# Reciprocals between differences and log ratios, and two scalar operations ahead of two sums, in the middle stage of a fused attention and MLP kernel

**Trace summary.** How to read it: one execution, slowest core, us unless ns; L and a number is a source line. 1 busy time by engine, 2 the same in 40 slices (tenths; PEclk the granted TensorE clock), 3 DMA queues, 4 the chain that set the end, 5 groups by cost and what they waited for, 6 DMA issues and landing times.

```text
span 254.7 us, 6046 instructions
## 1 busy us (share of the span) xinstructions
PE 210.6 (83%) x1777; PEld 179.9 (71%) x1777; DVE 222.1 (87%) x842; ACT 216.8 (85%) x781; POOL 191.7 (75%) x255
## 2 busy tenths in 40 slices
PE   2686585987499888887899999999999999998621
PEld 1664463776387666666699999988998999987610
DVE  1899999998899999999535889999999999999983
ACT  4599999998999999989997889988888777876673
POOL 2476656768899999994887696969789688666773
PEclk9999999799989999999999999999999999999955
DMA  4677555540000000000318199797988999887614
GB/s 134 190 206 192 164 151 155 164 111 17 3 3 3 0 3 0 4 3 1 44 15 93 21 104 129 104 148 118 138 129 121 134 138 118 130 129 114 99 42 124
DMA packets 50816, 23.52 MB, mean 92 GB/s; under 512 B 9312, under 2 KB 50656, under 8 KB 50784
## 3 DMA queue, kind: packets, MB, share of 16 engines
q0 software_dynamic: 15856, 7.87, 27.9%
q1 hardware_dynamic: 34496, 15.08, 21.8%
q10 hardware_dynamic: 432, 0.20, 0.4%
HBM read 9.37 MB, written 4.19 MB: 53 GB/s over the span
## 4 chain that ended last, share of the span: by engine, by line
POOL 30%; DVE 23%; issue 11%; PE 6%; ACT 4%; DVEq 0%; POOLq 0%; ACTq 0%
POOL F L426 6%; POOL xrstd L468 5%; POOL orstd L461 4%; POOL F L482 3%; DVE q_c L878 3%; DVE LN_c L888 3%; PE bank L1094 3%; DVE F L915 3%; POOL q_c L389 3%; DVE F L938 2%; DVE xstat L949 2%; POOL LN_c L413 2%; DVE LN_c L958 2%; POOL E_c L401 2%; DVE F L943 2%
## 5 line engine op out<-in xcount | busy, mean ns | idle before, releaser
L1094 PEld LDWEIGHTS bank<-W2T,TQK 128*128 128x128 f32 x512 | 62.9, 191 | 4.7 <-ACT TQK L579 1.2
L1094 PE MATMUL bank<-W2T,TQK 128*128 128x128 f32 x512 | 64.6, 278 | 1.1 <-ACT TQK L579 1.1
L579 ACT ACTIVATE TQK<-bank,b1c 128x512 f32<-128x512 f32 (+1 forms) x68 | 42.9, 663 | 4.9 <-PE bank L1087 4.4
L468 POOL TENSOR_TENSOR xrstd<-xvar,pow_c 128x4 f32<-128x4 f32 (+1 forms) x17 | 18.6, 1093 | 20.2 <-DVE xvar L783 20.2
L376 POOL TENSOR_TENSOR xrstd<-xvar,pow_c 128x4 f32<-128x4 f32 x16 | 16.8, 1053 | 22.0 <-DVE xvar L783 22.0
L1085 PE MATMUL bank<-hTh,W1h 128*128 128x512 f32 (+1 forms) x68 | 30.1, 442 | 0.8 <-DVE hTl L868 0.8
L426 POOL DMA_DIRECT2D F<-rows x17 | 26.0, 1529 | 3.7 <-DVE E_c L863 3.7
L1086 PE MATMUL bank<-hTl,W1h 128*128 128x512 f32 (+1 forms) x68 | 26.0, 382 | 0.0
L1087 PE MATMUL bank<-hTh,W1l 128*128 128x512 f32 (+1 forms) x68 | 25.8, 380 | 0.0
L1043 PE MATMUL bank<-WdT,vT_c 128*128 128x128 f32 x128 | 20.6, 310 | 4.2 <-ACT vT_c L546 3.4
L1043 PEld LDWEIGHTS bank<-WdT,vT_c 128*128 128x128 f32 x128 | 17.9, 216 | 7.0 <-ACT vT_c L546 6.9
(11 more groups left out here) (134 smaller groups left out, 669.0 us busy)
## 6 DMA issues: line engine op xcount, KB each, us to landing
F<-rows POOLq DMA_DIRECT2D x29, 256.0 KB, 4.7
LN_c<-in_ctx_dram SPq DMA_DIRECT2D x16, 256.0 KB, 2.9
X<-in_x_dram SPq DMA_DIRECT2D x16, 256.0 KB, 3.2
out_dram<-F SPq DMA_DIRECT2D x15, 256.0 KB, 2.4
LN_c<-in_L_xattn_W_dram SPq DMA_DIRECT2D x1, 256.0 KB, 3.6
lT_c<-in_L_xattn_W_dram SPq DMA_DIRECT2D x1, 256.0 KB, 3.4
F<-rows POOLq DMA_DIRECT2D x2, 128.0 KB, 4.8
out_dram<-F SPq DMA_DIRECT2D x2, 128.0 KB, 1.8
```

The costliest lines, as they stand in the source:

```text
L468: pool.tensor_tensor(buf(xrstd, x1, G), buf(xvar, x1, G), pow_c[:, 0:x1.g], ALU.pow).then_inc(x1_rstd, 1)
L579: act.activation(hid(m, j), m1_bank(m, j), ACT.Gelu, bias=b1c[:, j:j + 1]).then_inc(gelu_ready, 1)
L1094: last = pe.matmul(M2_B[m.buf][:, i * D:(i + 1) * D], hid(m, j)[:, i * D:(i + 1) * D], W2T[:, j * D:(j + 1) * D], start=(j == 0 and i == 0 ...
```

**Timings so far.**

- median of 3 runs: 256.37 us (255.97 to 257.3)
- the profiled execution: 256.61 us, span 254.7 us
- busy share of the span: VectorE 87%, ScalarE 85%, TensorE 83%, GpSimd 75%
- 80 to 110 us (stage two): VectorE busy: 29.70 of 30 us
- one steady step, from the start of VectorE's differences to the next: 98.37 to 101.83 us
- GpSimd in this step: k parts / q scaled / difference / log shifted / log ratio: 1.01 / 0.60 / 0.51 / 0.64 / 0.46 us
- GpSimd's difference, VectorE's differences (start and time): 101.98 + 0.51, 101.83 + 1.18 us
- ScalarE's idle time in a step, before it takes the transposed log ratios: 0.31 us
- 80 to 110 us: GpSimd, ScalarE, TensorE busy: 27.71, 27.63, 25.87 of 30 us

**Reference program.**

```python
# x, ctx: (128, 64, 128) float32; q = layernorm(x), k = v = ctx
q_prob, k_prob = prob(q), prob(ctx)    # tanh(.)*0.499 + 0.5, over its row sum
log_ratio = log(q_prob) - log(k_prob)
sid = einsum('bnd,bmd->bnm', q_prob - k_prob, log_ratio)
attn_feat = softmax(-sid / sqrt(D)) @ v
f = (v - attn_feat) @ W_diff.T + b_diff + q
o = layernorm(gelu(layernorm(f) @ W1.T + b1) @ W2.T + b2 + f)
x = x + o
x = x + float16(fp8(layernorm(x))) @ float16(fp8(weight)).T + bias
```

**Change tried.** On VectorE the reciprocals of the softmax sums of piece n - 2 stand between the differences and the log ratios of piece n, for pieces 2 to 12; for the others they stay directly ahead of the update of F. On GpSimd, from piece 1 on, the scaling of the fourth tile's q part and the shift of its logarithm come one after the other, and then the sum and the difference that read them. Piece 0 keeps its order.

```diff
--- before.py
+++ after.py
@@ -390,31 +390,46 @@
                                               per_tile(SHIFT, k, i), ALU.mult, ALU.add)
                 last.then_inc(kpart, 1)
 
+            def q_scaled(k, i):
+                pool.wait_ge(kpart, k.n + 1)
+                pool.tensor_scalar(qpart_c, all_tile(TQ, k, i), per_tile(GAINQ, k, i), None,
+                                   ALU.mult).then_inc(qpart, 1)
+
+            def difference(k, i):
+                pool.wait_ge(qpart, k.n + 1)
+                pool.tensor_tensor(tile(diff_c, k, i), qpart_c, tile(diff_c, k, i),
+                                   ALU.add).then_inc(diff_pool, 1)
+
+            def log_shifted(k, i):
+                pool.wait_ge(ln_ready, k.n + 1)
+                if is_piece(k, 0):
+                    pool.wait_ge(lratio, 1)
+                if is_piece(k, LRATIOS):
+                    pool.wait_ge(lratio, 2)
+                pool.tensor_scalar(ln_tile(0, k, i), ln_tile(0, k, i), per_tile(LRATIO, k, i), None,
+                                   ALU.add).then_inc(lnq_pool, 1)
+
+            def log_ratio(k, i):
+                pool.wait_ge(lnq_pool, k.n + 1)
+                pool.tensor_tensor(ln_tile(1, k, i), ln_tile(0, k, i), ln_tile(1, k, i),
+                                   ALU.subtract).then_inc(lr_pool, 1)
+
             def phase2(at):
                 k = at(0)
                 if k.live:
                     if k.n > 1:
                         kparts(k)
-                    if k.g == G:
-                        i = G - 1
-                        pool.wait_ge(kpart, k.n + 1)
-                        pool.tensor_scalar(qpart_c, all_tile(TQ, k, i), per_tile(GAINQ, k, i), None,
-                                           ALU.mult).then_inc(qpart, 1)
-                        pool.wait_ge(qpart, k.n + 1)
-                        pool.tensor_tensor(tile(diff_c, k, i), qpart_c, tile(diff_c, k, i),
-                                           ALU.add).then_inc(diff_pool, 1)
-                        if is_piece(k, 0):
-                            kparts(pairs[1])
-                        pool.wait_ge(ln_ready, k.n + 1)
-                        if is_piece(k, 0):
-                            pool.wait_ge(lratio, 1)
-                        if is_piece(k, LRATIOS):
-                            pool.wait_ge(lratio, 2)
-                        pool.tensor_scalar(ln_tile(0, k, i), ln_tile(0, k, i), per_tile(LRATIO, k, i), None,
-                                           ALU.add).then_inc(lnq_pool, 1)
-                        pool.wait_ge(lnq_pool, k.n + 1)
-                        pool.tensor_tensor(ln_tile(1, k, i), ln_tile(0, k, i), ln_tile(1, k, i),
-                                           ALU.subtract).then_inc(lr_pool, 1)
+                    if is_piece(k, 0):
+                        q_scaled(k, G - 1)
+                        difference(k, G - 1)
+                        kparts(pairs[1])
+                        log_shifted(k, G - 1)
+                        log_ratio(k, G - 1)
+                    elif k.g == G:
+                        q_scaled(k, G - 1)
+                        log_shifted(k, G - 1)
+                        difference(k, G - 1)
+                        log_ratio(k, G - 1)
                 if is_piece(k, NA - 2):
                     add_to_x(chunks[NC - 1])
 
@@ -868,6 +883,17 @@
                 dve.tensor_tensor(buf(hTl, h), HT_B[:, 0:h.g * D], buf(hTh, h).bitcast(F32),
                                   ALU.subtract).then_inc(lo_ready, 1)
 
+            def in_course(k):
+                return k.live and 2 <= k.n < NA - 4
+
+            def inverses(k):
+                dve.wait_ge(ep_ps, k.n + 1)
+                for i in range(0, k.g, 2):
+                    o = k.buf * G + i
+                    last = dve.reciprocal(nrden[:, o:o + 2],
+                                          ep_bank(k, i)[:, :].rearrange("p (t w) -> p t w", w=EPW)[:, :, D])
+                last.then_inc(rden, 1)
+
             def phase2(at):
                 k = at(0)
                 if k.live:
@@ -879,6 +905,8 @@
                                                         scalar=per_tile(GAINQ, k, i),
                                                         in1=tile(diff_c, k, i), op0=ALU.mult, op1=ALU.add)
                     last.then_inc(diff_ready, 1)
+                    if in_course(at(2)):
+                        inverses(at(2))
                     dve.wait_ge(ln_ready, k.n + 1)
                     if is_piece(k, 0):
                         dve.wait_ge(lratio, 1)
@@ -903,12 +931,8 @@
                 if is_piece(k, NA - 2):
                     lower_half(pieces[0])
                 if k.live:
-                    dve.wait_ge(ep_ps, k.n + 1)
-                    for i in range(0, k.g, 2):
-                        o = k.buf * G + i
-                        last = dve.reciprocal(nrden[:, o:o + 2],
-                                              ep_bank(k, i)[:, :].rearrange("p (t w) -> p t w", w=EPW)[:, :, D])
-                    last.then_inc(rden, 1)
+                    if not in_course(k):
+                        inverses(k)
                     dve.wait_ge(rden, k.n + 1)
                     for i in range(k.g):
                         ep = ep_bank(k, i)[:, (i % 2) * EPW:(i % 2) * EPW + D]
```

**Outcome.** About level: a run takes 0.4% less time than it did.

| | before | the change |
|---|---|---|
| median of 7 runs each | 256.81 us (255.97 to 257.3) | 255.77 us (255.04 to 256.32) |
| ratio to before | | 0.996, 95% interval 0.9941 to 0.998 |
| profiled execution, span | 256.61 us, 254.7 us | 255.62 us, 253.7 us |
| VectorE's differences of the last piece of four tiles start at | 112.22 us | 110.22 us |
| VectorE's first lower half (the first work of stage three after the exponentials) starts at | 122.30 us | 121.33 us |

What follows compares the result with a forecast made beforehand. VectorE and GpSimd were taken as the limit in stage two, with VectorE setting the gain: 11 steps x 0.11 = 1.2 us, so 256.37 - 1.2 = 255.2 us, range 254.0 to 256.5.

Steps and rivals of the forecast that it cites:

- The steady step: Stage two, VectorE and GpSimd almost without a pause: 3.46 us a step before, to shorten by about 0.11 us.
- the gain on GpSimd: Stage two, GpSimd: two waits of about 0.07 us go and some overlap is won, 0.15 to 0.2 us a step.
- VectorE sets the gain: Stage two, pieces 2 to 12: VectorE's saving alone counts, 11 steps x 0.11 = 1.2 us.
- the update's wait for the reciprocals: VectorE, steady step: the first update's 0.03 us wait goes and 0.08 us overlap is won, about 0.11 us.
- The third stage starts that much earlier, with nothing changed: Start of stage three: the whole 1.2 us saved in stage two arrives there, the stage itself unchanged.
- no new wait: VectorE's reciprocals, due near 99.5 us, need products of E and PV that end at 98.89 us.
- GpSimd's later difference: Steady step: GpSimd's difference ends 0.64 us later, near 103.1 us; TensorE's 0.40 us of idle time takes that up.
- ScalarE's idle time: Steady step: ScalarE's 0.31 us of idle time covers log ratios that come 0.16 us later within the step.
- The way to a slower time: Steady steps: GpSimd's closer operations slow VectorE's six by 0.03 us each, giving 257.1 us; chance of over 0.5% slower 0.10.

**Why the prediction was right in its time and wrong in its steps.**

The forecast was 255.2 us, 1.2 us less than before, and the range 254.0 to 256.5; measured was 255.77 us, a ratio of 0.996 (0.9941 to 0.998) or 1.0 us less than the 256.81 of before. The forecast had started from 256.37, the median of three executions; 0.44 of the 0.57 us between forecast and measurement is that starting value. That the saving came out near the forecast is luck in part: stage two gained 0.8 us more than the 1.2 forecast, and 1.0 us was lost again on the way into stage three.

The main cause of the outcome, in short: the two engines that work without a pause in stage two hold each other's operations up. Reordering both took 0.21 us off a step (3.46 to 3.25 us), and then one long operation of GpSimd met one of VectorE's and gave 1.01 us back.

**The steady step was mis-sized, because the gain on GpSimd and in the hold-up between the two engines was put at nothing.** The prediction said that VectorE sets the gain, 0.11 us a step over 11 steps, from the end of the update's wait for the reciprocals. The step fell by 0.21 us, from 3.46 to 3.25, and the last four-tile piece began 2.00 us earlier. The 0.11 us were there: from the first reciprocal to the next group 0.14 us pass, 0.26 before. The other 0.10 us came out of stretch, operations that last longer because of what the other engine does beside them. Where they are held up least, three differences take 0.83 us (with GpSimd's new order alone) and three log ratios 0.87 (in the changed kernel), but they took 1.10 and 1.06 in the step of before, 0.46 us of stretch in all, and 1.19 and 0.88 after. GpSimd too had been stretched before: with the reciprocals moved alone its k parts took 0.91 us instead of 1.01 and its difference 0.46 instead of 0.51.

Each part of the change shortened the step without the other. With the reciprocals moved alone the step was 3.31 us and the kernel took 255.0 us against 256.26 (ratio 0.9946, 0.9927 to 0.9965), no worse than the whole change. With GpSimd's new order alone the step was 3.32 us, with VectorE's wait still in it, and the kernel took 255.68 us (ratio 0.9981, 0.9955 to 1.0007). Together they gave 3.25, less than the sum of both. And 0.27 us of extra reciprocals a step in the changed kernel cost 0.08 (one execution), while 0.44 us of extra scaling on GpSimd cost 0.26 and left VectorE waiting for it (one execution). So neither engine's own work alone sets the step; each gives up stretch when the other changes.

**"The third stage starts that much earlier, with nothing changed" failed, and this is why only 1.0 of 2.0 us arrived.** Once in the stage, in the step of the last four-tile piece, GpSimd adds a row to 128 x 512 elements of X, 1.29 us with both operands in SBUF. In the kernel before it took 1.27 us beside VectorE's updates of F, which read PSUM, and held nothing up. With the faster steps it met the log ratios, whose tensors both lie in SBUF: one of them took 1349 ns, with a median of 360, and the three 1.93 us instead of 0.95. From that piece's differences to the first lower half of stage three 11.11 us passed, 10.08 before. With the addition taken behind the stage the same way took 10.10 us: the meeting had cost 1.01 us. With the addition one piece later it stretched the differences of a two-tile piece, which had the time (10.12 us), and the kernel took 254.57 us against 256.26, ratio 0.9929 (0.9908 to 0.995). With either part of the change alone the addition stood beside the updates of F, and the way took 10.19 and 9.92 us. The cost is read from one profiled execution of each kernel; the total with the addition behind the stage (ratio 0.9948, 0.9923 to 0.9974) cannot be told from the whole change's 0.996.

The Trainium skill, "SBUF — State Buffer", section "Who interferes with whom", says that a VectorE instruction with two SBUF inputs contends with a GpSimd instruction that reads SBUF, and that one with at most one SBUF input outside the 2-port modes does not. By that, the trace agrees: the log ratio stood for nearly the whole addition, while in the kernel before, beside the same addition, the updates of F kept their 1.12 us for four. The same section of the Trainium skill calls the contention "an exclusive lock". By the rows the hold ends a little before the recorded end of GpSimd's operation, whether that is long or short. The log ratio started at 111.87 us and the addition is recorded until 113.07; it ended at 113.22. A difference of the kernel before started at 98.63 us, beside GpSimd's sum from 98.52 to 99.03, and ended at 99.17. Both ended 0.14 to 0.15 us behind the recorded end, while a free one takes 0.34 us from start to end, so, as far as GpSimd's recorded ends are exact, each was held about 0.2 us less long than if it had stood until the recorded end.

**What held.** The wait that goes on VectorE was as said, 0.12 us by the rows for a forecast of 0.11. The reciprocals met no new wait in the steady steps, TensorE took up GpSimd's later difference, and ScalarE's idle time shrank to (26.00 - 25.34) / 8 = 0.08 us a step between 82 and 108 us, and still the profile shows no wait of VectorE or GpSimd for it there. ScalarE has become the next limit, with 25.34 / 8 = 3.17 us of busy time in a step of 3.25.

**The way to a slower time** that was named, VectorE's operations stretched by GpSimd's nearer ones, was the right mechanism in the wrong place: in the steps the stretch fell from 0.46 to about 0.36 us, and in one single step it rose by 1 us.

Left open: why the changed kernel is 0.26 us behind at piece 4, with GpSimd's shift of the logarithm ahead of its difference from piece 1 on; with the reciprocals moved alone the way from piece 1 to piece 4 took 11.26 us as before (11.25), in the whole change 11.47. Open as well: what chooses the pattern into which the two engines settle. Up to the last addition, a kernel with the whole change had even steps of 3.25 us in one profiled execution and steps of GpSimd alternating between 3.12 and 3.51 in another.

**What to carry to other kernels.**

Where two engines hold each other up, a busy share near 100% says nothing of which one is the limit: compare the time of the same operation where it is held up least, and take each engine's own sum; if both sums are shorter than the step, expect a change on either engine to move it. Before shortening a steady step, look for the rare long GpSimd operation with both operands in SBUF and ask what it will stand beside when the steps move; put it where VectorE reads PSUM or waits. A gain should be read twice, in the step and where the next stage starts, since here half of it was gone in between. Where a change has two parts, time each alone: here the reciprocals' part alone did as well as both.

**What the runs showed of the hardware that was not expected.**

- One VectorE operation of 128 x 128 with both tensors in SBUF took 1349 ns beside a GpSimd addition of 1.29 us, where the median of its neighbours was 360 ns; beside GpSimd's short sums (0.46 and 0.51 us) single ones took 600 and 540 ns in the profile before.
- The hold-up goes both ways: GpSimd's shift of the logarithm, with one tensor operand, took 0.60 us in the changed kernel and 0.79 with VectorE's reciprocals in their old place, GpSimd's own order being the same.
- Two engines can both work without a pause and both be longer than their work: in the profile before, both were at 3.46 us a step, where VectorE's groups held up least come to 3.00 us (0.83 + 0.87 + 0.26 + 1.04), and GpSimd took 3.31 us for the same operations in the same order once the reciprocals had moved.
- Both a long and a short hold ended about 0.2 us before they would have if the VectorE operation had stood until the recorded end of GpSimd's: it ended 0.15 us behind a 1.29 us addition and 0.14 us behind a 0.51 us sum.
